# A residual add kept in scaled units: x is scaled in place on ScalarE ahead of it, and the factor back is applied by the readers

### Which function is being tuned?

```python
def _rk4_step(q, p, drive, coupling, bias):          # four derivatives; each needs tanh(q) @ coupling.T
    ...
    q_next = jnp.clip(q_next, -CLAMP, CLAMP)
    return (q_next, p_next)
...
(_, _), q_trace = jax.lax.scan(scan_fn, (cond, cond), drive_tbn)   # 64 steps, the drive is x
x1 = x + q_trace                                     # the residual add
xn = _rms_norm(x1, g_norm) * (1.0 + scale) + shift   # scale, shift from cond @ W_emb + b_emb
qkv = xn @ W_qkv
... # per-head rms norm, 16 heads, softmax attention over 64 steps
return x1 + o + o @ W_out
```

### What does the change do?

x of each tile and chunk is multiplied in place on ScalarE by scale / step size (`gain_x`, 32 calls of 128 x 128), after the drive has been made from it. `add_x1` becomes a plain addition of q and this x, so `x1_tile` is held in q's units. The factor back (`x1_scale`) stands in ScalarE's squares of x1, in the copy of its row that is stored, and in one more VectorE instruction on the norm's weight `gs`. `add_x1` of a tile's first step waits for the four `gain_x` of the tile. Two tables that place waits on an already set semaphore (`line_up`) are different, too.

```diff
--- before.py
+++ after.py
@@ -79,7 +79,7 @@
     PGAIN = [float(BASE[s][PP] / STEP[s]) for s in range(4)]
     QTOP = [float(PNEXT[i] * STEP_IN[i]) for i in range(4)]
     PTOP = float(PNEXT[PP])
-    FACTORS = STEP_IN + [(h ** 3 / 3.0) ** 0.5 for h in STEP_IN] + [CLAMP / STEP_IN[0], -CLAMP / STEP_IN[0], CLAMP - P_SHIFT, -CLAMP - P_SHIFT]
+    FACTORS = STEP_IN + [(h ** 3 / 3.0) ** 0.5 for h in STEP_IN] + [CLAMP / STEP_IN[0], -CLAMP / STEP_IN[0], CLAMP - P_SHIFT, -CLAMP - P_SHIFT, 1.0 / STEP_IN[0]]
     SQ_LIMIT = STEP_IN[0] * CLAMP ** 2 / 3.0
     assert all(abs(BASE[s][DR] / STEP[s] - 1.0) < 1e-12 for s in range(4)) and abs(PNEXT[DR]) < 1e-15
     for s in range(4):
@@ -178,10 +178,11 @@
         exponent = sb("exponent", [P, 1])
         scale = sb("scale", [P, 1])
         unscale = sb("unscale", [P, 1])
-        factors = sb("factors", [P, 2 * STAGES + 4])
-        scaled_factors = sb("scaled_factors", [P, 2 * STAGES + 4])
+        factors = sb("factors", [P, 2 * STAGES + 5])
+        scaled_factors = sb("scaled_factors", [P, 2 * STAGES + 5])
         q_scale, sq_scale = scaled_factors[:, 0:STAGES], scaled_factors[:, STAGES:2 * STAGES]
         q_limit, p_limit = scaled_factors[:, 2 * STAGES:2 * STAGES + 2], scaled_factors[:, 2 * STAGES + 2:2 * STAGES + 4]
+        x_gain, x1_scale = scaled_factors[:, 2 * STAGES + 4:2 * STAGES + 5], q_scale[:, 0:1]
 
 
         x_all = sb("x_all", [P, T, CB])
@@ -280,6 +281,7 @@
             sem(n) for n in ("sq_ready", "term_ready", "known_ready"))
         q1_ready, p_ready, p_part_ready, p_sum_first, p_sum_step = (
             sem(n) for n in ("q1_ready", "p_ready", "p_part_ready", "p_sum_first", "p_sum_step"))
+        x_gained = sem("x_gained")
         x_scaled_ready, drive_first, drive_ready, pd_ready = (sem(n) for n in ("x_scaled_ready", "drive_first", "drive_ready", "pd_ready"))
         base2_step, base3_step, floor_ready = sem("base2_step"), sem("base3_step"), sem("floor_ready")
 
@@ -308,8 +310,8 @@
         oT_hi_ready, oT_lo_ready, Y_ready, Y_copied, y_ready, y_last_ready, wout_one_ready = (
             sem(n) for n in ("oT_hi_ready", "oT_lo_ready", "Y_ready", "Y_copied", "y_ready", "y_last_ready", "wout_one_ready"))
 
-        DVE_LINE_UP = [(17, 20), (48, 51), (89, 92), (112, 112), (140, 143), (156, 163), (173, 173), (179, 183), (191, 193), (198, 203), (216, 223), (233, 233), (239, 243), (251, 253)]
-        ACT_LINE_UP = [(1, 3), (34, 35), (48, 51), (62, 92), (70, 72), (83, 84), (135, 148), (145, 148), (167, 180), (177, 180), (199, 212), (209, 212), (231, 244), (234, 244), (247, 253)]
+        DVE_LINE_UP = [(7, 19), (18, 19), (27, 29), (38, 39), (44, 49), (56, 59), (67, 69), (75, 79), (92, 99), (115, 119), (127, 129), (135, 139), (152, 159), (175, 179), (187, 189), (205, 209), (212, 219), (227, 229), (235, 239)]
+        ACT_LINE_UP = [(15, 17), (33, 33), (48, 49), (59, 61), (68, 71), (84, 92), (125, 125), (140, 148), (168, 180), (180, 180), (200, 212), (212, 212), (232, 244), (234, 244), (247, 253)]
 
         def line_up(eng, table, n):
 
@@ -404,10 +406,11 @@
         HEADS_AT = [23, 23, 23, 23, 24, 25, 25, 25, 26, 26, 26, 26, 27, 27, 27, 27,
                     34, 34, 34, 35, 35, 35, 35, 36, 37, 37, 37, 37, 41, 41, 41, 41]
         QT_AT, KT_AT, QT_COPY_AT, KT_COPY_AT = [31, 32, 34, 35], [46, 47, 50, 51], [38, 39], [53, 54]
+        X_GAIN_AT, X_GAIN_FIRST_AT = [16, 17, 20, 33], [3, 3, 5, 5]
         DRIVE_AT, LASTS = [13, 15, 19, 29], KT_COPY_AT[1] + 1
 
 
-        EMB_AT, EMB_PER_SLOT, GS_AT, SHIFT_HI_AT, SHIFT_LO_AT, SHIFT_AT = 1, 2, [12, 17, 18], [14, 15, 16, 17], [15, 17, 19, 21], 18
+        EMB_AT, EMB_PER_SLOT, GS_AT, SHIFT_HI_AT, SHIFT_LO_AT, SHIFT_AT = 1, 2, [12, 17, 18, 19], [14, 15, 16, 17], [15, 17, 19, 21], 18
         SHIFT_COPY_AT = [29, 30, 34, 35, 42, 43]
 
         PIECE = 256
@@ -829,6 +832,10 @@
                 if tile < LAST:
                     for c in (c for c in range(C) if DRIVE_AT[c] == i):
                         scale_drive(tile + 1, c, range(TT))
+                for c in (c for c in range(C) if X_GAIN_FIRST_AT[c] == slot):
+                    gain_x(0, c)
+                for c in (c for c in range(C) if (slot - X_GAIN_AT[c]) % SLOTS == 0 and 0 <= (slot - X_GAIN_AT[c]) // SLOTS < LAST):
+                    gain_x((slot - X_GAIN_AT[c]) // SLOTS + 1, c)
                 for tile, i in at(slot):
                     for k in (k for k in range(2) if HI_AT[k] == i):
                         split_xg(tile, pair(k), 2)
@@ -836,7 +843,7 @@
                         act.wait_ge(x1_turned, tile + 1)
                         if tile:
                             act.wait_ge(mean_ready, tile)
-                        act.activation(x1_sq[:, :, :].rearrange("p c n -> p (c n)"), ps_tile[tile], ACT.Square,
+                        act.activation(x1_sq[:, :, :].rearrange("p c n -> p (c n)"), ps_tile[tile], ACT.Square, scale=x1_scale,
                                        accum_out=row_sq[:, 0:1]).then_inc(row_sq_ready, 1)
                     if i == ROW_AT:
                         copy_x1_row(tile, slice(0, N), 2)
@@ -907,7 +914,7 @@
                 act.wait_ge(x1_turned, tile + 1)
                 if tile:
                     act.wait_ge(x1_stored, 16 * tile)
-                act.activation(x1_row[:, cols], ps_tile[tile][:, cols], ACT.Copy).then_inc(x1_row_ready, count)
+                act.activation(x1_row[:, cols], ps_tile[tile][:, cols], ACT.Copy, scale=x1_scale).then_inc(x1_row_ready, count)
 
             def scale_drive(tile, c, steps):
 
@@ -919,6 +926,14 @@
                 rows = slice(steps[0], steps[-1] + 1)
                 act.activation(drive[tile % 2][:, rows, cols], x_all[:, tile * TT + steps[0]:tile * TT + steps[-1] + 1, cols],
                                ACT.Identity, bias=bias_s[:, c:c + 1], scale=scale[:, 0:1]).then_inc(drive_ready, 1)
+
+            def gain_x(tile, c):
+
+                if tile == 0:
+                    act.wait_ge(scalars_ready, 2)
+                    act.wait_ge(drive_first, 1)
+                part = x_all[:, tile * TT:(tile + 1) * TT, c * B:(c + 1) * B]
+                act.activation(part, part, ACT.Copy, scale=x_gain).then_inc(x_gained, 1)
 
             def split_p(t, s):
 
@@ -985,7 +1000,7 @@
 
 
             act.wait_ge(x1_ready, T)
-            act.activation(x1_sq[:, :, :], x1_flat(LAST), ACT.Square).then_inc(x1_sq_ready, C)
+            act.activation(x1_sq[:, :, :], x1_flat(LAST), ACT.Square, scale=x1_scale).then_inc(x1_sq_ready, C)
             for c in range(C):
                 split_xg(LAST, c, 1)
             def square_row(tile, part):
@@ -1175,9 +1190,12 @@
                 elif step == 1:
                     dve.wait_ge(emb_done, 2 * C)
                     dve.tensor_tensor(gs[:, :, :], ps_gain, cols(b_emb_col[:, 0:C]), ALU.add).then_inc(emb_step, 1)
+                elif step == 2:
+                    dve.wait_ge(emb_step, 1)
+                    stt(gs[:, :, :], gs[:, :, :], 1.0, cols(g_norm_col[:, :]), ALU.add, ALU.mult).then_inc(emb_step, 1)
                 else:
-                    dve.wait_ge(emb_step, 1)
-                    stt(gs[:, :, :], gs[:, :, :], 1.0, cols(g_norm_col[:, :]), ALU.add, ALU.mult).then_inc(emb_ready, 1)
+                    dve.wait_ge(emb_step, 2)
+                    dve.tensor_scalar(gs[:, :, :], gs[:, :, :], x1_scale, None, ALU.mult).then_inc(emb_ready, 1)
 
             def head_gains(step):
 
@@ -1213,8 +1231,10 @@
                 if k == 0 and tile >= 2:
                     dve.wait_ge(x1_turned, tile - 1)
                     dve.wait_ge(xg_ready, C * (tile - 1))
-                stt(x1_tile[tile % 2][:, :, k, :], q1[:, :].rearrange("p (c b) -> p c b", b=B), q_scale[:, 0:1],
-                    x_all[:, t, :].rearrange("p (c b) -> p c b", b=B), ALU.mult, ALU.add)._wait_ge(q1_ready, t + 2).then_inc(x1_ready, 1)
+                if k == 0:
+                    dve.wait_ge(x_gained, C * (tile + 1))
+                dve.tensor_tensor(x1_tile[tile % 2][:, :, k, :], q1[:, :].rearrange("p (c b) -> p c b", b=B),
+                                  x_all[:, t, :].rearrange("p (c b) -> p c b", b=B), ALU.add)._wait_ge(q1_ready, t + 2).then_inc(x1_ready, 1)
 
             def add_to(dst, src, weight, other):
                 return stt(dst, src, weight, other, ALU.mult, ALU.add)
```

### What does the profiler show before the change?

How to read it: one execution, slowest core, us unless ns; L and a number is a source line. 1 busy time by engine, 2 the same in 40 slices (tenths; PEclk the granted TensorE clock), 3 DMA queues, 4 the chain that set the end, 5 groups by cost and what they waited for, 6 DMA issues and landing times.

```text
span 446.9 us, 23529 instructions; the slowest of 8 cores (443.8 to 447.1 us)
## 1 busy us (share of the span) xinstructions
PE 418.1 (94%) x7292; PEld 314.1 (70%) x7292; DVE 404.4 (91%) x2636; ACT 316.1 (71%) x1698; POOL 285.3 (64%) x620
## 2 busy tenths in 40 slices
PE   0399999999999999999999999999999999889996
PEld 0399877766777777777777776777676767768874
DVE  2799799999999999999999999999999998688871
ACT  1357576667878787878687868786887686867751
POOL 2437687457788878887867786777778673013441
PEclk9999999999999999999999999999999999999999
DMA  7990000010002000200020001001100200454552
GB/s 161 330 338 26 4 3 4 4 26 5 4 1 76 4 5 2 74 5 3 4 76 4 3 12 66 5 3 40 38 4 3 59 21 0 140 171 151 156 168 94
DMA packets 10499, 25.65 MB, mean 57 GB/s; under 512 B 1800, under 2 KB 1800, under 8 KB 9992
## 3 DMA queue, kind: packets, MB, share of 16 engines
q1 hardware_dynamic: 9800, 23.60, 16.9%
q10 hardware_dynamic: 576, 0.56, 0.4%
HBM read 15.64 MB, written 8.39 MB: 54 GB/s over the span
## 4 chain that ended last, share of the span: by engine, by line
PE 84%; DVE 6%; DMA 3%; issue 3%; ACT 2%; POOL 2%; ACTq 0%; DVEq 0%; POOLq 0%
PE psum L618 30%; PE psum L630 18%; PE psum L606 17%; PE psum L764 5%; PE psum L532 3%; DMA bias_col<-bias_c 3%; PE psum L625 3%; PE psum L569 2%; PE psum L708 2%; PE psum L749 1%; PE psum L720 1%; PE psum L653 1%; DVE coup_lo L1371 1%; POOL head_rms L1522 1%; DVE row_sum L1408 1%
## 5 line engine op out<-in xcount | busy, mean ns | idle before, releaser
L618 PEld LDWEIGHTS psum<-tanh_delta,coup_hi 128*128 128x128 f16 x4096 | 121.0, 96 | 34.5 <-DVE tanh_delta L1246 11.3
L618 PE MATMUL psum<-tanh_delta,coup_hi 128*128 128x16 f16 x4096 | 143.7, 170 | 0.7 <-DVE tanh_delta L1246 0.7
L630 PE MATMUL psum<-coup_hi,ident 128*128 128x256 f16 x628 | 125.2, 270 | 1.4 <-DVE stage_out L1196 1.4
L941 ACT ACTIVATE tanh_f<-stage_out 128x32 f32<-128x32 f32 x384 | 67.2, 221 | 64.7 <-DVE stage_out L1196 63.2
L1512 POOL TENSOR_TENSOR pd_part<-p_part,drive 128x64 f32<-128x64 f32 x192 | 60.3, 328 | 42.9 <-ACT p_part L927 42.8
L1196 DVE TENSOR_TENSOR stage_out<-psum,known 128x32 f32<-128x32 f32 x512 | 74.3, 186 | 5.7 <-PE psum L618 3.4
L1220 DVE SCALAR_TENSOR_TENSOR psum<-stage_out,psum 128x64 f32<-128x64 f32 x320 | 70.5, 220 | 0.0
L630 PEld LDWEIGHTS psum<-coup_hi,ident 128*128 128x128 f16 x628 | 43.7, 96 | 34.5 <-issue 32.3
L618 PEld LDWEIGHTS psum<-tanh_moved,coup_lo 128*128 128x128 f16 x1000 | 46.9, 99 | 23.1 <-issue 17.1
L618 PE MATMUL psum<-tanh_moved,coup_lo 128*128 128x16 f16 x1000 | 61.6, 170 | 0.5 <-DVE stage_out L1196 0.3
L1246 DVE TENSOR_TENSOR tanh_delta<-tanh_f,psum 128x32 f16<-128x32 f32 x384 | 58.9, 187 | 0.5
(11 more groups left out here) (168 smaller groups left out, 888.9 us busy)
## 6 DMA issues: line engine op xcount, KB each, us to landing
v_scratch<-v_row SPq DMA_DIRECT2D x14, 256.0 KB
wqkv_f<-w_qkv SPq DMA_DIRECT2D x1, 3072.0 KB, 24.0
x_all<-v_scratch SPq DMA_DIRECT2D x6, 512.0 KB
x_all<-x_T SPq DMA_DIRECT2D x4, 512.0 KB, 25.4
wemb_f<-w_emb SPq DMA_DIRECT2D x1, 2048.0 KB, 16.3
x_scratch<-x_row SPq DMA_DIRECT2D x8, 256.0 KB
x_in<-x_scratch SPq DMA_DIRECT2D x8, 256.0 KB, 4.1
out<-wemb_f SPq DMA_DIRECT2D x8, 256.0 KB, 3.8
```

The costliest lines, as they stand in the source:

```text
L618: mm = pe.matmul(ps_chunk(chunk), w[:, k, chunk * P:(chunk + 1) * P], x[:, k, :], start=(anew and k == 0 and chunk % 2 == 0), stop=(k == C ...
L630: pe.matmul(ps_fill[:, 0:FILL_PIECE], ident_16[:, :], coup_hi[:, 0, 0:FILL_PIECE], start=False, stop=True, skip_group_check=True)
L941: act.activation(tanh_of(n)[:, half], stage_in(n)[:, half], ACT.Tanh, scale=to_q[s]).then_inc(tanh_f32_ready, 1)
```

### How fast was the old version?

| | |
|---|---|
| time, median of 3 runs | 448.9 us (447.82 to 449.2) |
| profiled execution | 450.1 us, span of its slowest core 447.1 us |
| spans of the 8 cores | 443.8 to 447.1 us |
| granted TensorE clock | 0.999 to 1.0 on every core |
| busy share of the span | PE 94%, DVE 91%, ACT 71%, POOL 64% |
| first and last `add_x1` | start at 28.7 and 370.3 us |

### Did it help?

Change in run time: -0.47%.

| | before | after |
|---|---|---|
| time, median of 14 runs each | 449.12 us (447.56 to 450.85) | 447.23 us (446.08 to 448.68) |
| ratio of the two | | 0.9953, 95% interval 0.9938 to 0.9967 |
| profiled execution, span of its slowest core | 450.1 us, 447.1 us | 446.7 us, 443.7 us |
| scan, first to last gather, mean of 8 cores | 349.25 us | 346.39 us |
| from the last gather to the end, mean of 8 cores | 77.50 us | 77.99 us |

The kernel became faster by 0.47% by the ratio; the two medians differ by 1.9 us. The last two rows are read off the timelines of all cores: the scan gives 2.9 us and the part behind it takes 0.5 us back.

What follows compares the result with a forecast made beforehand. The prediction took the scan to be bound by the latency of a loop through four engines, VectorE included. From 448.9 us it took 4.4 us saved and added 1.0 us of costs: 445.5 us, range 443.6 to 448.2 us.

Steps and rivals of the forecast that it cites:

- The bound: a latency loop with VectorE in it, not TensorE's 94%: Scan: latency of a loop through four engines limits it, VectorE inside; TensorE's high busy share holds filling matmuls.
- 0.07 us per step, 64 steps, 4.4 us: Stage 3, `own` to `known`: plain `add_x1` leaves `known` bound by `own` alone, saving 0.07 us per step, about 4.4 us.
- The scaling on ScalarE, 0.7 us for late tanhs and 0.2 us in the first tile: Stage 0 slots: 0.05 us reaches the tanh over 14 calls, 0.7 us; first tile, with weight copies, perhaps 0.2 us.
- The tail, 0.1 us for the scales: Last tile's square and row: scale operands cost 0.1 us.
- The way to the other side, every stage 0 call holding up the tanh: Stage 0: 14 calls each delay tanh 0.48 us, costing 6.7 us; about 451.3 us; chance of over 0.3% slower 0.09.
- the added costs forecast, 1.0 us: ScalarE calls and last tile: 0.7 us late tanhs, perhaps 0.2 us first tile, 0.1 us scale operands.

### Why the prediction came out right, and where its steps failed

The prediction was 445.5 us, in a range of 443.6 to 448.2, with 0.80 for faster. The time is 447.23 us, 0.47% faster where 0.8% was forecast. The main cause of the gain is shown: the residual add on VectorE no longer reads its multiplier from SBUF, which takes it from 277 to 218 ns, and it stood between two steps (`own`, `known`) of the loop that bounds the scan. With that multiplier alone replaced by a constant the kernel took 446.4 us, ratio 0.994 to the kernel before.

- **The bound: a latency loop with VectorE in it, not TensorE's 94%.** Right. `known` starts 0.27 us after `own` now, and the gather follows it nearly as closely as before (0.256 us after 0.248 us).
- **0.07 us per step, 64 steps, 4.4 us.** The mechanism was right, the size was off. In the last six tiles the stages 3 without a tile's first residual add shrank from 1.368 to 1.315 us, by 0.053 us. The one pair of rows read before gave 0.35 us from `own` to `known`, but the average of these stages is 0.335 us; it fell to 0.275 us, and 0.008 us of that was lost again ahead of the gather. Summed over the scan the stages 3 shrank by 2.87 us.
- **The new wait was not in the sum.** The change puts a wait for the scaling directly ahead of each tile's first residual add. From tile 2 on it stands there behind two others. The scaling is long done, yet `add_x1` starts 0.06 us later than before, which takes that stage's gain away (1.392 before, 1.397 us after). With the wait moved to a place where VectorE is idle the stage took 1.328 us. Six of these are 0.4 us. In tiles 0 and 1, where it is the only wait there, it cost nothing (0.142 us from `own` to `add_x1` with it and without it).
- **The scaling on ScalarE, 0.7 us for late tanhs and 0.2 us in the first tile.** Missed: the first stage 0 of a tile with a call is 1.355 us against 1.352 before, and all stages other than stage 3, summed over the scan, changed by 0.01 us. A call takes 387 ns, not the 479 ns of the drive that it was priced by, and fits the idle time.
- **The tail, 0.1 us for the scales.** Missed: the tail, from the last gather to the end, is 0.5 us longer on all cores (77.50 to 77.99 us). The scales do slow the row copies, below, but with those of the last tile taken away the tail stayed at 78.05 us, and with the scales in place and the tables of before it was 77.56 us. So all but 0.06 us of it comes with the new tables in this stream; on the kernel before, the same tables left the tail at 77.52 us. With nothing but waits added to the kernel before it was 77.22 us: the number of instructions ahead of the tail moves it.
- **The way to the other side, every stage 0 call holding up the tanh.** It didn't occur. The real one was not seen by the prediction, which left the two tables of waits out of its sum. With the tables of before the same change takes 451.8 us, ratio 1.0071, slower than the kernel before. The step that failed is that only the work of the added instructions was priced, not their number, and that no term stood for the tables, which make up for it.

How the last point works is shown by two runs. 50 waits on a semaphore long set, at the places of the added instructions and with no scaling at all, made the kernel before slower by 1.06%; from the third tile on, the 19 stages that grew most are those that grow when the change's real instructions are there, and in each of them the late instruction is number 60 past a multiple of 128 in its engine's stream. So the cost is in the position of the stream. And the new tables on the kernel before cost 0.39%: they are no gain in themselves, they fit one stream. Together, as ratios to the kernel before: added instructions with the old tables and the old add 1.0149, the cheaper add takes that to 1.0071, and the refitted tables take it to 0.9953. That the added costs forecast, 1.0 us, are near the 0.4 us of the wait and the 0.5 us of the tail is chance; the scaling that they were mostly put on cost nothing that shows.

What stays open: what makes the break, and why it is not seen at some positions; and of the 1.0149 for all added instructions with the old add against 1.0106 for waits alone (the intervals are 0.0017 and 0.0027 wide to each side), how much is the scaling work. In the profiled executions the two scans differ by 0.28 us only and the tails by 0.41 us (means of 8 cores).

The copies of the row of x1, ScalarE lines of before and then of after (duration min, median, max in ns):

```profile
L910 ACT ACTIVATE x_row<-psum x9: 368/575/578, 91.7 to 386.2; 128x512 f32<-128x512 f32 x7, 128x256 f32<-128x256 f32 x2
```

```profile
L917 ACT ACTIVATE x_row<-psum,scaled_factors x9: 463/668/671, 89.7 to 382.5; 128x512 f32<-128x512 f32 x7, 128x256 f32<-128x256 f32 x2
```

A scale read from SBUF adds 93 ns to an activation. The Trainium skill, "ScalarE: Activation LUTs", section "What ACT_TABLE_LOAD costs", has about 93 ns for each such operand; this case's rows agree.

### What carries over to other kernels?

An operand of one value per partition costs on VectorE and ScalarE even if the tile is small (here 0.06 and 0.09 us); in a loop bound by latency, fold it into something outside the loop, and put the waits that come with it where the engine is idle anyway, not between two steps of the loop. When a change adds instructions to the stream of an engine in such a loop, its cost isn't only their work: compare single stages of the two traces, and test with harmless waits in their place. A layout of padding that was fitted to one stream has to be fitted again before the change is judged.

### What did the runs show of the hardware?

- VectorE, 128 x 64 in fp32: 277 ns with the multiplier from SBUF, 217 ns with a constant, 218 ns as a plain addition. ScalarE, 128 x 512: 575 and 668 ns.
- A satisfied wait between two VectorE instructions cost nothing when it was alone there: 0.142 us from `own` to `add_x1` with one wait between them and with none. As the third in a row it put the second instruction off by 0.06 to 0.07 us: 0.217 us with three waits, against 0.158 us with two in the kernel before and 0.148 us with two and the plain addition.
- Breaks in the streams. In the kernel with 50 waits added, the delayed instruction in each of the 19 stages from 64 on that grew most is number 60 past a multiple of 128 in the stream of VectorE (14 stages) or ScalarE (5 stages). On VectorE it is number 956, 2492 and 2620 in stages 71, 193 and 202, which grew by 0.43, 0.15 and 0.31 us. The code arrives while the kernel runs, as the page of the profile before has it: queue 8 of kind "instruction" with 59 packets and 0.97 MB, 16.4 KB each. The Trainium skill, "Runtime: NRT & Kernel Launch", section "Instruction fetch mechanics", says that the instruction memory is refilled in blocks of 256 instructions and that crossing one is mostly hidden. Here the distances on VectorE and on ScalarE were multiples of 128, and where a break met the loop it was not hidden: together up to 1% of the time. That the refill is what makes the break was not tested.
